# First expert tile: second tile's convolution half behind the last contraction index, third tile's transposition one index sooner

## What was changed

In tile 0, the seventh index (loop position 6) of bank 3 and the first half of tile 1's convolution move from in front of loop position 7 of banks 0 and 1 to behind it; bank 3's part joins its last index at the end of the tile. The transposition of tile 2's weighted matrix moves from the end of position 5 to the end of position 4. Instructions are the same in number and size; only their order on TensorE differs.

```diff
                             second(0, 0, 2, 0, 4)
                         if n == 7:
                             lora_first(2)
-                            second(0, 0, 3, 6, 7)
-                            conv(1, 0)
                         second(0, 0, 0, n, n + 1, q_done if n == J - 1 else None)
                         second(0, 0, 1, n, n + 1, k_done if n == J - 1 else None)
...
-                        if n == 5:
+                        if n == 4:
                             pe.wait_ge(mix_read[2], TILES)
                             tw_turn(2)
...
-                if nxt and not at(t, 0):
+                if nxt:
                     conv(t + 1, 0)
...
                 if not at(t, TILES - 1):
-                    second(t, u, 3, 7 if at(t, 0) else 0, 8)
+                    second(t, u, 3, 6 if at(t, 0) else 0, 8)
```

## The program it belongs to

```python
x = x + L0_ffn(L0_cond(x))
x = x + L1_ffn(L1_cond(x))

def L0_ffn(x):                       # main + routed low-rank experts
    w = ...                          # top-2 gates with a capacity, per token
    tmp = einsum('ni,eir->enr', x, lora_A) * w.T[:, :, None]
    return x @ weight.T + einsum('enr,ero->no', tmp, lora_B) / 16

def L1_cond(x):                      # grouped convolution, 9 taps
    return conv1d(x, weight, groups=4) + ctx[:, :, None] + bias[None, :, None]

def L1_ffn(x):                       # softmax-weighted low-rank experts
    q, k = x @ Wq.T, x @ Wk.T        # 8 heads of 32
    w = softmax(sum(q * k, -1) / sqrt(32))
    h = einsum('bsi,eri->bser', x, A)
    return x @ W.T + b + einsum('bse,bser,eor->bso', w, h, Bm)
```

## Baseline

| | |
|---|---|
| time, median of 3 | 1270.41 us |
| the profiled execution: its time, its span | 1271.19 us, 1269.4 us |
| TensorE busy | 1261.6 us (99%) |
| VectorE busy | 846.9 us (67%) |
| ScalarE busy | 307.0 us (24%) |
| GpSimd busy | 235.1 us (19%) |
| chain that ended last | TensorE 98%, VectorE 2% |
| mean granted TensorE clock | 0.999 |

### One profiled run, no edit

One profiled execution on the slowest core, in us unless ns is written; L12 is line 12 of the kernel. 1 busy time (PEld: TensorE's weight loads), 2 busy tenths in 40 slices (PEclk: granted clock), 3 DMA queues, 4 the chain that ended last, 5 costly groups with the idle time before them and its releaser, 6 DMA issues.

```text
span 1269.4 us, 21216 instructions
## 1 busy us (share of the span) xinstructions
PE 1261.6 (99%) x6967; PEld 1171.2 (92%) x6967; DVE 846.9 (67%) x2171; ACT 307.0 (24%) x654; POOL 235.1 (19%) x170
## 2 busy tenths in 40 slices
PE   9999999999999999999999999999999999999998
PEld 8999999999999999889889888888888988988887
DVE  7877766767667677665765675675676576567563
ACT  6333322222322244121121121121112112112110
POOL 1244522222322232001001001000100100100100
PEclk9999999999999999999999999999999999999999
DMA  8354433333333366423323323422422332332310
GB/s 289 120 156 146 152 109 118 134 121 116 108 114 119 99 229 209 121 75 119 88 70 106 104 70 90 121 70 88 116 78 78 118 85 70 108 103 70 95 46 34
DMA packets 84888, 141.57 MB, mean 112 GB/s; under 512 B 6768, under 2 KB 53360, under 8 KB 84848
## 3 DMA queue, kind: packets, MB, share of 16 engines
q1 hardware_dynamic: 84848, 141.06, 36.5%
HBM read 88.59 MB, written 52.45 MB: 111 GB/s over the span
## 4 chain that ended last, share of the span: by engine, by line
PE 98%; DVE 2%; issue 0%; ACT 0%; DVEq 0%; ACTq 0%
PE ps L1343 30%; PE ps L1345 29%; PE ps L1344 29%; PE ps L1512 5%; PE ps L1514 2%; DVE weights L958 0%; PE ps L1501 0%; PE ps L1351 0%; PE ps L1478 0%; PE ps L1610 0%; DVE mixs L968 0%; DVE mixw L967 0%; PE ps L1397 0%; PE ps L1396 0%; PE ps L1400 0%
## 5 line engine op out<-in xcount | busy, mean ns | idle before, releaser
L1343 PE MATMUL ps<-weights,lhs_h 128*128 128x512 f32 (+3 forms) x1408 | 498.7, 354 | 0.7 <-DVE mix_hl L1158 0.7
L1344 PE MATMUL ps<-weights,lhs_h 128*128 128x512 f32 (+3 forms) x1408 | 490.3, 348 | 0.0
L1345 PE MATMUL ps<-weights,lhs_l 128*128 128x512 f32 (+3 forms) x1408 | 489.8, 348 | 0.0
L1343 PEld LDWEIGHTS ps<-weights,lhs_h 128*128 128x128 f32 x1408 | 265.2, 188 | 24.8 <-DVE mix_hl L1158 1.1
L1345 PEld LDWEIGHTS ps<-weights,lhs_l 128*128 128x128 f32 x1408 | 264.8, 188 | 20.7
L1344 PEld LDWEIGHTS ps<-weights,lhs_h 128*128 128x128 f32 x1408 | 265.2, 188 | 19.9
L713 POOL TENSOR_TENSOR xo<-row,wsum 128x512 f32<-128x512 f32 x60 | 76.9, 1310 | 652.7 <-DMA out_x<-xo 652.7
L1343 PE MATMUL ps<-weights 128*128 128x396 f32 (+1 forms) x376 | 128.9, 343 | 0.0
L1345 PE MATMUL ps<-weights 128*128 128x396 f32 (+1 forms) x376 | 128.6, 342 | 0.0
L1344 PE MATMUL ps<-weights 128*128 128x396 f32 (+1 forms) x376 | 128.5, 342 | 0.0
L1229 DVE TENSOR_TENSOR whole<-ps,whole 64x256 f32<-64x256 f32 x240 | 101.3, 422 | 7.7
(11 more groups left out here) (201 smaller groups left out, 1627.8 us busy)
## 6 DMA issues: line engine op xcount, KB each, us to landing
row<-spill SPq DMA_DIRECT2D x30, 576.0 KB, 4.3
z<-x_round SPq DMA_DIRECT2D x64, 256.0 KB, 5.1
out_x<-xo SPq DMA_DIRECT2D x31, 512.0 KB, 2.7
xo<-in_xt SPq DMA_DIRECT2D x30, 512.0 KB, 3.4
x_round<-row SPq DMA_DIRECT2D x60, 256.0 KB, 2.1
row<-in_xr SPq DMA_DIRECT2D x31, 394.0 KB, 3.2
spill<-row SPq DMA_DIRECT2D x31, 394.0 KB, 3.4
row<-in_xr SPq DMA_DIRECT2D x32, 198.0 KB, 2.4
```

What stands on the lines that cost most here:

```text
L1343: pe.matmul(out_ap, lhs[0], rhs[0], start=first, stop=False, skip_group_check=True)
L1344: pe.matmul(out_ap, lhs[0], rhs[1], start=False, stop=False, skip_group_check=True)
L1345: return pe.matmul(out_ap, lhs[1], rhs[0], start=False, stop=last, skip_group_check=True)
```

## Forecast, written ahead of the run

TensorE, busy 99% of the span, was taken as the bound; waits of 0.69 and 1.85 us plus 1.67 us of clock sum to 4.21 us, and some tenths of restart, giving 1266.0 us, range 1264.9 to 1268.0.

## Measured

New time over old: 0.9971, so close to no change.

| | before | after |
|---|---|---|
| median of 11 runs | 1270.47 us | 1266.81 us |
| lowest to highest | 1269.54 to 1271.72 us | 1266.24 to 1267.51 us (10 runs) |
| ratio, 95% interval | | 0.9971 (0.9962 to 0.9981) |
| profiled execution: time, span | 1271.19, 1269.4 us | 1266.60, 1264.8 us |
| mean granted TensorE clock | 0.999 | 1.000 |

The change makes the kernel 0.29% faster: 3.66 us by the medians. An eleventh run of the changed kernel, at a mean granted clock of 0.655 (1762.94 us), is left out of its spread and of the ratio.

The account below looks back on a forecast made before the run.

Parts of the forecast that it names:

- First wait: First expert tile, low half of the third tile's transposed matrix, TensorE restarting at 501.44: the 0.69 us wait goes.
- Second wait: First expert tile, behind the last index: VectorE ends near 513.8, TensorE arrives near 514.2, so the 1.85 us wait goes.
- Clock: Behind the second wait, 3.40 us at 0.51 of full clock: TensorE should stay at 2.4 GHz, giving back 1.67 us.
- The sum: Whole kernel: 0.69 + 1.85 + 1.67 = 4.21 us and some tenths of restart; 1266.0 us, 0.35% faster.
- terms for the waits and restarts: First expert tile: waits of 0.69 and 1.85 us go, and some tenths of restart with them.
- The feared way to slower: Last index waits for weight halves; a second low-clock stretch (1.67 us) and wait join the old: 1273.2 us; slower 0.03.

## Review

### Why the prediction was right, and which term was too large

The main cause: TensorE is the bound (99% of the span), and the change takes away two waits of it in the first expert tile, 0.69 and 1.85 us, by giving it other work until the input is there: 2.98 us in the traces, with the slow restarts behind the waits. With the second wait goes a stretch of low clock that hit about half of the executions, some 0.7 us on the median. No later tile gives the time back: in the traces TensorE is 4.61 us ahead in the next tile and the spans differ by 4.6 us. The kernel went from 1270.47 to 1266.81 us; 1266.0 was forecast, within 1264.9 to 1268.0.

- **First wait, forecast to go: right.** The transposed matrix's low half was needed as soon as it was made; one index of about 1.6 us put in between covers the two copies, and the low half is now ready 0.78 us ahead. With only the transposition moved the kernel took 1269.60 against 1270.55 us; that ratio's interval includes 1, but among runs of full mean clock it is 1268.86 against 1269.78 us, and its trace shows this wait gone and the other one unchanged at 1.85 us. The 0.78 us are not the same in every execution: in one, with the same program up to there, a transfer that came 1.3 us later brought 0.37 us of this wait back.
- **Second wait, forecast to go with 0.4 us to spare: right, 0.64 us to spare.** TensorE was forecast at 514.2 us, VectorE's halves near 513.8. Before, the last matmul ahead of the wait starts at 515.19 us and takes 0.23; less the 0.9 us from the first wait that gives 514.5, not 514.2. Measured were 514.46 and 513.82 us, so the margin was larger than forecast. The tile's last product needs the softmax weights, and the softmax needs q and k. With a convolution half and a part of bank 3 moved behind the last index of q and k, and the first wait gone, VectorE starts on them 3.48 us sooner, while TensorE has the moved work to fill its time. Without the transposition's move this part alone gave 1267.69 against 1270.55 us. With idle time of 2.18 us put back at the same place, and the new order kept, the kernel took 1269.73 us: what counts is the idle time, not the order.
- **Clock, forecast to give back 1.67 us: right in kind, too large as a term.** Behind the second wait the trace before shows 3.40 us at 0.51 of full clock, the 1.2 GHz level; after the change it is 1.00 there. That the idle time causes it was shown by eight useless matmuls in its place: the product started at the same time (517.34 against 517.44 us), and the mean clock was 1.000 in all 11 runs. The step that failed was to take the one profiled execution for all. It had the low clock and took 1271.19 us; of 32 runs of the kernel before, 17 show a mean clock below 1.000 (median 1270.91 us) and 15 show 1.000 (1269.78 us). The 1.67 us are those of one execution that was hit; the medians of the two kinds differ by 1.13 us, and why by less than 1.67 stays open. On the median the useless matmuls gave back 0.92 us.
- **The sum.** By executions whose clock did not fall, 1269.78 to 1266.8 us is 3.0 us, which is the two waits with their restarts (0.80 + 2.18 in the traces). The remaining 0.7 us up to 3.66 is the clock, by the median. The forecast's clock term of 1.67 us was thus about 1.0 us too large, and its terms for the waits and restarts (4.41 - 1.67 = 2.74 us) about 0.2 us too small; together they make up most of the 0.8 us between the forecast and the measured time.
- **The feared way to slower**, the earlier last index meeting late weight halves, did not occur: VectorE made them from 502.01 to 503.90 us, and TensorE came to them at 505.64, 1.74 us later.

The Trainium skill's page "TensorE: Matmul & The Clock Gate", in Part 1, section "What's actually happening", says of the low clock at a kernel's start that it is run-variable: how many matmuls it catches differs from execution to execution of the same kernel. No run here counts those; a fall in mid-kernel, here behind the second wait, differed from execution to execution too: 17 of 32 executions of one kernel were below a mean clock of 1.000.

### What to carry to other kernels

When an engine that is the bound waits for a short chain of others, issue first what starts the chain and keep independent work to fill the time until it ends: 2.48 us of work moved behind q and k covered a wait of 1.85 us with no work saved. Price a wait of TensorE at its length plus the low clock that may follow, but before that clock goes into the sum in full, look at how many executions show it in their mean clock, and compare the profiled execution's time with the others: here it took 1271.19 us, above all three runs known at the time of the forecast (1269.56 to 1270.66 us), which could have warned that it was not a typical one.

### What was not expected of the hardware

An idle time of only 1.85 us on TensorE was enough for a stretch of 3.40 us at the lower clock, starting about a microsecond after work had begun again, and about half of the executions of an unchanged kernel were hit. In the trace before, the stretch ahead of the one at 0.51:

```profile
517.50:518.50 1.00, 1.00 (x5) 0.79 (x6) 1.00 (x4) 0.99 (x4) 0.00 (x0) 0.95 0.00 0
```

A wait of 0.69 us in the same trace left the clock at 1.00 (501 to 506 us). The clock is a part of the spread: 32 runs of the kernel before cover 1269.08 to 1272.15 us, the 15 of them at 1.000 1269.08 to 1270.78 us, and ten of the changed kernel 1266.24 to 1267.51 us. It is not the whole: with the eight useless matmuls in the wait three of 11 runs, all at 1.000, lay about 1 us above the median of the rest, and what they lost was not found.
